# Decoder layer with routed experts: order of the work between the second attention and the routed tiles

## The diff under test

On TensorE, the shared function is split in two: the hidden products of group 0 come ahead of the first ranking, those of group 1 ahead of the turning of the second half's tokens, and each group's output products stay behind. Tokens 2 and 3 are turned before the first logits. The 45 offsets are loaded ahead of the last early shared group. On ScalarE the high part of w1 is made before the second half's deviations; on VectorE the low part follows the second half's even scaling, and the table of the tiles' experts is made in a function of its own, for the first half behind that low part. Two banks of PSUM change their use, and three waits with them.

```diff
--- before.py
+++ after.py
@@ -213,7 +213,7 @@
         spread_e = spare[:, 3 * B * ROUTED:3 * B * ROUTED + ROUTED * ROUTED].rearrange("p (e a) -> p e a", a=ROUTED)
         past = spare[:, 4 * B * ROUTED:]
         count_n, count_m = sb("count_n", [P, ROUTED], U32), sb("count_m", [P, ROUTED], U32)
-        begin, end = sb("begin", [P, ROUTED]), sb("end", [P, ROUTED])
+        begin, end = sb("begin", [P, ROUTED]), sb("end", [P, 2, ROUTED])
         var_e, shift3 = sb("var_e", [P, B]), sb("shift3", [P, B])
         dest_f, dest = sb("dest_f", [P, TOP_K, B]), sb("dest", [P, TOP_K, B], U32)
         tile_e = sb("tile_e", [1, ALL_TILES])
@@ -293,7 +293,7 @@
 
         S_BANK, QK_BANK, EVEN, ODD = 0, 4, 6, 7
         T_BANKS, L_BANKS = ((0, 1), (5, 6)), (2, 7)
-        COUNT_BANKS, ROW_BANKS = (1, 6), (3, 7)
+        COUNT_BANK, ROW_BANKS = 6, (5, 7)
 
         def heads_bank(b):
 
@@ -737,32 +737,31 @@
                 exp_tops(s - 1)
                 if s == 3:
                     deviations2(2, slice(LN2_FIRST, B))
-            copy_turned(0)
-            copy_turned(1)
+            for g in range(HALF_GROUPS):
+                copy_turned(g)
 
             copy_spec(GROUPS - 1)
             copy_ctx(GROUPS - 2)
             copy_values(GROUPS - 2)
-            copy_turned(2)
-            copy_turned(3)
             copy_mix(GROUPS - 2)
             exp_logits(0)
             exp_tops(GROUPS - 1)
 
             copy_ctx(GROUPS - 1)
             copy_mix(GROUPS - 1)
+            shared_silu(0)
             copy_values(GROUPS - 1)
+            w1_flat = w1_sb.rearrange("p n f -> p (n f)")[:, 0:W1_COLS]
+            act.wait_ge(w1_ready, 4)
+            nc.scalar.activation(w1_hi, w1_flat, ACT.Copy).then_inc(w1_split, 1)
             deviations(1)
-            shared_silu(0)
+            shared_silu(1)
             scale_odd(1)
             for g in range(HALF_GROUPS, GROUPS):
                 copy_turned(g)
             exp_logits(1)
-            for g in range(1, EARLY):
+            for g in range(2, EARLY):
                 shared_silu(g)
-            w1_flat = w1_sb.rearrange("p n f -> p (n f)")[:, 0:W1_COLS]
-            act.wait_ge(w1_ready, 4)
-            nc.scalar.activation(w1_hi, w1_flat, ACT.Copy).then_inc(w1_split, 1)
 
             def tile_slot(s):
                 if s.at_least(0):
@@ -1132,11 +1131,12 @@
                 b = slice(h * HALF, (h + 1) * HALF)
 
                 dve.wait_ge(ranked, 2 * (h + 1))
-                then(nc.vector.tensor_scalar(count_n[:], bank(COUNT_BANKS[h])[:, 0:ROUTED], float(P - 1), None, ALU.add))
+                then(nc.vector.tensor_scalar(count_n[:], bank(COUNT_BANK)[:, 0:ROUTED], float(P - 1), None, ALU.add))
                 then(nc.vector.tensor_scalar(count_m[:], count_n[:], 0xFFFF - (P - 1), None, ALU.bitwise_and))
                 then(nc.vector.tensor_tensor(spread_e, count_m[:].unsqueeze(1).broadcast_to([P, ROUTED, ROUTED]),
                                              before_e, ALU.mult))
                 then(nc.vector.tensor_reduce(begin[:], spread_e, AX_X, ALU.add))
+                nc.vector.tensor_tensor(end[:, h], begin[:], count_m[:], ALU.add)
 
                 then(nc.vector.tensor_tensor(
                     place[:, b], bank(ROW_BANKS[h])[:, 0:HALF * ROUTED].rearrange("p (b e) -> p b e", e=ROUTED),
@@ -1146,10 +1146,11 @@
                     then(nc.vector.tensor_reduce(dest_f[:, k, b], picks[k][:, b], AX_X, ALU.add))
                 nc.vector.tensor_copy(dest[:, :, b], dest_f[:, :, b]).then_inc(dest_ready, 1)
 
-                then(nc.vector.tensor_tensor(end[:], begin[:], count_m[:], ALU.add))
+            def tile_experts(h):
+
                 behind = past[0:1, 0:TILES * ROUTED].rearrange("p (j e) -> p j e", e=ROUTED)
                 tiles = tile_e[:, h * TILES:(h + 1) * TILES]
-                then(nc.vector.tensor_tensor(behind, end[0:1].unsqueeze(1).broadcast_to([1, TILES, ROUTED]),
+                then(nc.vector.tensor_tensor(behind, end[0:1, h].unsqueeze(1).broadcast_to([1, TILES, ROUTED]),
                                              tile_start[0:1].unsqueeze(2).broadcast_to([1, TILES, ROUTED]), ALU.is_le))
                 then(nc.vector.tensor_reduce(tiles, behind, AX_X, ALU.add))
                 then(nc.vector.tensor_scalar(tiles, tiles, float(ROUTED - 1), float(HID), ALU.min, ALU.mult))
@@ -1196,16 +1197,18 @@
             half_moments(1)
             scales3(1)
             scale_even(1)
+            dve.wait_ge(w1_split, 1)
+            nc.vector.tensor_tensor(w1_lo, w1_sb.rearrange("p n f -> p (n f)")[:, 0:W1_COLS], w1_hi.bitcast(F32), ALU.subtract)\
+                .then_inc(w1_split, 1)
+            tile_experts(0)
+            add_shared(0, 4)
             shift_logits(1)
-            add_shared(0, 4)
             choose(1)
             plan(1)
+            tile_experts(1)
             add_shared(1, 5)
             for g in range(2, EARLY):
                 add_shared(g, 4 + g % 2)
-            dve.wait_ge(w1_split, 1)
-            nc.vector.tensor_tensor(w1_lo, w1_sb.rearrange("p n f -> p (n f)")[:, 0:W1_COLS], w1_hi.bitcast(F32), ALU.subtract)\
-                .then_inc(w1_split, 1)
 
             def tile_slot(s):
                 dve.wait_ge(tile_turned, s.count(1))
@@ -1552,8 +1555,7 @@
                     pe.wait_ge(freq_ready, GROUPS)
                 if g == HALF_GROUPS:
 
-                    pe.wait_ge(tops, GROUPS * (2 * G))
-                    pe.wait_ge(ctx_o_ready, GROUPS)
+                    pe.wait_ge(dest_ready, 1)
                 pe.wait_ge(xr_odd_ready if g % 2 else xr_even_ready, (g // 2 + 1) * G)
                 if g % HALF_GROUPS >= 2:
                     pe.wait_ge(xrT_ready, back2 + 1)
@@ -1584,7 +1586,8 @@
                 pe.wait_ge(xrT_ready, (h + 1) * HALF_GROUPS)
                 if h == 0:
 
-                    pe.wait_ge(hats_ready, GROUPS)
+                    pe.wait_ge(tops, GROUPS * (2 * G))
+                    pe.wait_ge(ctx_o_ready, GROUPS)
                 else:
 
                     pe.wait_ge(logits_shifted, 2)
@@ -1596,17 +1599,20 @@
                                             start=False, stop=True, skip_group_check=True)
                 last.then_inc(ranked, 1)
                 for b in range(HALF):
-                    last = nc.tensor.matmul(bank(COUNT_BANKS[h])[:, 0:ROUTED], ones_h[:], half[:, b * ROUTED:(b + 1) * ROUTED],
+                    last = nc.tensor.matmul(bank(COUNT_BANK)[:, 0:ROUTED], ones_h[:], half[:, b * ROUTED:(b + 1) * ROUTED],
                                             start=(b == 0), stop=(b == HALF - 1))
                 last.then_inc(ranked, 1)
 
 
-            def shared(g, b):
+            def shared_hidden(g):
 
                 for m in range(SHARED):
                     for c in range(CH):
                         nc.tensor.matmul(bank(2 * m + c), w1_sb[:, ROUTED + m, c * P:(c + 1) * P],
-                                         xrT[:, bass.ds(g * GT, GT)], start=True, stop=True).then_inc(hidden_made, 1)
+                                         xrT[:, g * GT:(g + 1) * GT], start=True, stop=True).then_inc(hidden_made, 1)
+
+            def shared_out(g, b):
+
                 for m in range(SHARED):
                     for c in range(CH):
                         pe.wait_ge(hidden_ready, g * (SHARED * CH) + m * CH + c + 1)
@@ -1617,6 +1623,20 @@
                                                     w2_sb[:, ROUTED + m, c, :], start=(m == 0 and t == 0 and c == 0),
                                                     stop=(c == CH - 1), skip_group_check=True)
                 last.then_inc(shared_made, 1)
+
+            def shared(g, b):
+
+                shared_hidden(g)
+                shared_out(g, b)
+
+            pairs = [pe.alloc_register(f"w_offsets_{n}") for n in range(TILES)]
+            offsets = {}
+
+            def load_experts():
+
+                pe.wait_ge(plan_ready, 1)
+                for n in range(0, TILES, TILES // 3):
+                    pe.reg_load(pairs[n:n + TILES // 3], w_offset[0:1, n:n + TILES // 3])
 
             turn_spec(0)
             project_heads(B - G)
@@ -1641,45 +1661,47 @@
                 turn_mix(s - 2)
 
             cross(GROUPS - 3)
+            turn_tokens(2)
+            turn_tokens(3)
+            project_logits(0)
+            project_logits(1)
             turn_spec(GROUPS - 1)
             project_ctx(GROUPS - 2)
-            project_logits(0)
-            project_logits(1)
-            turn_tokens(2)
-            turn_tokens(3)
+            project_logits(2)
+            project_logits(3)
             project_values(GROUPS - 2)
             correlate(GROUPS - 1)
-            project_logits(2)
-            project_logits(3)
             turn_mix(GROUPS - 2)
 
             project_ctx(GROUPS - 1)
             cross(GROUPS - 2)
             pe.wait_ge(mixT_ready, GROUPS - 1)
             turn_mix(GROUPS - 1)
+            pe.wait_ge(w1_ready, 4)
```

(18 more changed lines are left out.)

## The computation

```python
def _ffn(xn, rw, W1, W2):
    ms = jnp.mean(xn * xn, axis=-1, keepdims=True)
    h = xn * jax.lax.rsqrt(ms + RMS_EPS) * rw
    return jax.nn.silu(h @ W1) @ W2
...
gates = jax.nn.softmax(xf @ router_w, axis=-1)
top_v, top_i = jax.lax.top_k(gates, TOP_K)
masked = jnp.zeros_like(gates).at[jnp.arange(N)[:, None], top_i].set(top_v)
masked = masked / (masked.sum(axis=-1, keepdims=True) + EPS)
routed = jax.vmap(lambda rw_, W1_, W2_: _ffn(xf, rw_, W1_, W2_))(rms_w, w1, w2)
routed_out = jnp.einsum('end,ne->nd', routed, masked)
shared = jax.vmap(lambda rw_, W1_, W2_: _ffn(xf, rw_, W1_, W2_))(rms_w_s, w1_s, w2_s).sum(0)
return (routed_out + shared).reshape(B, T, D)
...
x = x + _L0_ffn_ref(_layernorm(x, axis=-1), ...)
```

## Where the time went without the edit

| | before |
|---|---|
| median of 3 runs | 764.15 us (762.0 to 766.1) |
| the profiled execution: its time, its span | 765.56 us, 763.7 us |
| PE, PEld, DVE busy share | 85%, 73%, 70% |
| ACT, POOL busy share | 59%, 57% |
| PE busy and granted clock, 520 to 540 us | 11.46 of 20 us, 0.59 |
| PE busy and granted clock, 580 to 590 us | 2.36 of 10 us, 0.75 |
| PE busy and granted clock, 590 to 600 us | 2.58 of 10 us, 0.50 |

### Profiler output for the unedited kernel

One profiled execution on the slowest core, in us unless ns is written; L12 is line 12 of the kernel. 1 busy time (PEld: TensorE's weight loads), 2 busy tenths in 40 slices (PEclk: granted clock), 3 DMA queues, 4 the chain that ended last, 5 costly groups with the idle time before them and its releaser, 6 DMA issues.

```text
span 763.7 us, 25590 instructions
## 1 busy us (share of the span) xinstructions
PE 651.8 (85%) x9669; PEld 557.8 (73%) x9669; DVE 534.6 (70%) x1622; ACT 452.5 (59%) x1666; POOL 436.1 (57%) x401
## 2 busy tenths in 40 slices
PE   2668899999999999999986888975795799999970
PEld 1356788888888888888865776765573699999750
DVE  5958788888888888887874148886563466678322
ACT  3247887787887877877877546662542244444320
POOL 2644866686676776776752225540577750266474
PEclk9978999999999999999999899997798799999995
DMA  9870000000000000000000330000112243455432
GB/s 268 246 233 3 4 3 4 3 3 3 3 3 3 3 3 3 3 3 3 3 3 3 110 111 2 1 1 1 37 50 76 85 145 108 121 156 143 118 79 62
DMA packets 58613, 42.27 MB, mean 55 GB/s; under 512 B 5882, under 2 KB 53762, under 8 KB 58500
## 3 DMA queue, kind: packets, MB, share of 16 engines
q1 hardware_dynamic: 53952, 31.17, 14.3%
q0 software_dynamic: 4096, 8.40, 3.7%
q10 hardware_dynamic: 452, 1.13, 0.4%
HBM read 22.59 MB, written 18.09 MB: 53 GB/s over the span
## 4 chain that ended last, share of the span: by engine, by line
PE 65%; DVE 12%; issue 8%; POOL 7%; ACT 5%; DMA 2%; POOLq 0%; SPq 0%; DVEq 0%; ACTq 0%
PE banks L1339 8%; PE banks L1382 5%; PE banks L1722 5%; PE banks L1354 4%; PE banks L1294 4%; POOL arena_c L505 4%; PE banks L1397 4%; PE banks L1296 3%; PE banks L1295 3%; PE banks L1362 3%; PE banks L1705 3%; PE banks L1717 3%; PE banks L1405 2%; PE banks L1321 2%; PE banks L1322 2%
## 5 line engine op out<-in xcount | busy, mean ns | idle before, releaser
L561 ACT ACTIVATE arena_b<-banks,negmax 128x128 f32<-128x128 f32 (+1 forms) x512 | 168.6, 368 | 5.2 <-DVE negmax L918 5.1
L408 POOL TENSOR_TENSOR arena_a<-arena_a 128x1024 f32<-128x1024 f32 x64 | 153.0, 2391 | 32.6 <-DVE arena_a L902 32.6
L414 POOL TENSOR_TENSOR arena_b<-arena_b,rsums 128x384 f32<-128x384 f32 x128 | 103.5, 830 | 101.4 <-DVE rsums L928 101.4
L902 DVE TENSOR_TENSOR arena_a<-banks,tabs 128x1024 f32<-128x1024 f32 x128 | 150.4, 1214 | 5.8 <-PE banks L1296 5.5
L561 ACT ACTIVATION_READ_ACCUMULATOR arena_b<-banks,negmax 128x1 f32 x512 | 120.6, 236 | 0.0
L571 ACT ACTIVATE arena_b<-banks 128x384 f32<-128x384 f32 x128 | 56.9, 499 | 77.9 <-PE banks L1382 77.6
L505 POOL DMA_INDIRECT arena_c<-y_rows,dest x64 | 61.3, 958 | 71.0 <-DMA y_rows<-arena_a 46.6
L488 POOL DMA_INDIRECT x_rows<-arena_c,dest x64 | 65.0, 1016 | 32.1 <-issue 19.2
L772 ACT ACTIVATE arena_a<-banks 128x256 f32<-128x256 f32 x90 | 34.5, 384 | 78.5 <-PE banks L1722 60.5
L1339 PE MATMUL banks<-wo_sb,arena_c 128*128 128x128 f32 x512 | 67.8, 289 | 5.8 <-ACT arena_c L579 2.4
L1339 PEld LDWEIGHTS banks<-wo_sb,arena_c 128*128 128x128 f32 x512 | 63.1, 202 | 10.5 <-issue 7.9
(11 more groups left out here) (202 smaller groups left out, 1602.0 us busy)
## 6 DMA issues: line engine op xcount, KB each, us to landing
x_rows<-zeros SPq DMA_DIRECT2D x2, 2880.0 KB, 17.9
arena_a<-x_rows SPq DMA_DIRECT2D x30, 192.0 KB, 2.5
y_rows<-arena_a SPq DMA_DIRECT2D x30, 192.0 KB
xs<-in_x SPq DMA_DIRECT2D x4, 512.0 KB, 11.6
arena_b<-in_w SPq DMA_DIRECT2D x1, 2048.0 KB, 9.9
out_x<-xs SPq DMA_DIRECT2D x8, 256.0 KB, 2.4
x_rows<-arena_c,dest POOLq DMA_INDIRECT x64, 2.2
arena_c<-y_rows,dest POOLq DMA_INDIRECT x64, 2.5
```

The costliest lines, as they stand in the source:

```text
L408: nc.gpsimd.tensor_tensor(qkT[:, s % 2, a], parts[:, m % 2, 0], parts[:, m % 2, 1], ALU.add).then_inc(rope_done, 1)
L414: nc.gpsimd.tensor_tensor(blocks, blocks, rsums[:, t % 2, a].unsqueeze(2).broadcast_to([P, BLOCKS, HT]), ALU.mult)\
L561: last = nc.scalar.activation(probs[:, t % 2, a, stretch(n)], bank(S_BANK + a)[:, stretch(n)], ACT.Exp, bias=negmax[:, a, n:n + 1], accum_ ...
L902: nc.vector.tensor_tensor(parts[:, m % 2].rearrange("p u h (n t) -> p (u h) n t", t=2 * T)[:, two], raw.unsqueeze(1).broadcast_to([P, 2, G ...
```

## Forecast, written ahead of the run

Between 510 and 597 us no engine is full; engines wait for each other, and the tiles' start at 596.67 us sets everything later. Sum: -3.8 - 5.5 + 1.8 + 1.5 = -6.0 us, giving 758.2 us, range 753.5 to 762.5.

## Measured

New time over old: 0.9916, so faster.

The changed kernel takes 757.88 us (median of 6 runs, 756.69 to 758.66) against 763.96 us for the kernel before in the same runs: ratio 0.9916, 95% interval 0.9896 to 0.9936, 6.1 us faster by the medians. The profiled execution took 757.09 us with a span of 755.3 us.

A forecast was written before the change was run, and what follows sets the result against it.

The forecast's parts named there:

- The low half of w1 leaves the chain: VectorE ahead of the routed tiles: the 3.81 us low half moves into VectorE's 11.08 us wait before the second half's logits; -3.8 us.
- The second half's logits come 5.5 us earlier: Before the second choice: shared hidden products fill TensorE's 5.52 us wait, output products leave the path, table moves behind; -5.5 us.
- The forecast's strongest objection: ScalarE's activation and odd scaling hold the second logits; mid-queue loads cost more than 3.8 us; then it ends at 766 us.
- The lower clock after the choice: TensorE idles while experts are chosen, so the products after it run at the lower clock; some 1.5 us given back.
- The register loads, counted at 0: The offsets' loads move ahead of the last early shared group but stay in TensorE's own queue; counted as 0 us.
- 1.8 us for the lower clock behind them: After the register loads TensorE's hidden products run at the lower clock, 5.38 against 3.60 us; 1.8 us given back.
- nothing to overlap: The moved register loads, about 2 us after the plan is there, were said to run beside no other work; counted 0.
- The 9.78 us in which nothing shown was awaited: Stretch ahead of the first routed tile, given to the three register loads of the 45 offsets, the only code there.
- Tiles and tail only shift: The routed tiles and the tail behind move with the -6.0 us sum, with no change of their own counted.

## Review

### Why the prediction was right in its size and wrong in its parts

The change made the kernel 6.1 us faster, 763.96 to 757.88 us, where 758.2 us was forecast. The main cause is that the low half of w1 (3.81 us of VectorE, right ahead of the tiles) moved into VectorE's wait for the second half's logits. Alone it gave 2.5 us (ratio 0.9967), and with it alone undone the whole change kept 0.9 us or nothing (ratio 0.9988). The rest of the gain can be had in two ways. With the first half's table of tile experts (1.9 us of VectorE, ahead of the second half's scaling) moved too, and TensorE's order and register loads as before, the kernel took 758.40 us, ratio 0.9917. With the table left in its place, and TensorE's new order and register loads, it took 759.03 us, ratio 0.9922. The whole change has 0.9916, so the two ways don't add up.

Stages below are counted from a point on TensorE, at about 510 us, up to which the code of all kernels is the same (the cross products of group 5).

- **The low half of w1 leaves the chain, 3.8 us.** Right. In the changed trace the subtraction runs at 540.64 to 544.5, and VectorE still waits 5.81 us behind it. Alone it was worth 2.5 to 2.8 us, and undone in the changed kernel 5.5 to 6 us. The latter is more than its length, as TensorE then stands 4.58 us ahead of the tiles and starts them at the lower clock.
- **The second half's logits come 5.5 us earlier, mostly by the new order of the shared products and the turning.** This is the step that failed, in size and in cause. They came 3.2 us earlier (2.6 in a second profile of the same program). With TensorE's order put back they came just as early (44.39 us, against 43.76 and 44.41 in two profiles of the changed program, and 46.98 before). With the table alone put back they came at 46.46, and with TensorE's old order the table's move brought them from 47.43 to 44.36. So the table brought them forward, for which the forecast had counted about 2 us of VectorE, and beside it the new order nothing. The order did start ScalarE's scaling of the odd groups 2.4 us earlier (32.08 instead of 34.53 us). But TensorE then waited 2.04 us for that scaling and 1.45 us for ScalarE's copy, and ran the turning and the logits' products at a granted clock of 0.57 to 0.51 (545 to 556 us), which used the 2.4 us up. The forecast's strongest objection had ScalarE hold the logits at their old time; ScalarE was part of it, the lower clock the other.
- **The lower clock after the choice, 1.5 us.** Right: 1.6 us, 5.28 us for the hidden products instead of 3.68 (5.68 in the second profile). It took back what was left of the new order's gain: in two kernels with the old order the second ranking starts at 53.78 and 54.22 us, with the new one at 52.56 and 53.44, and the hidden products behind it take 3.68 us.
- **The register loads, counted at 0, and 1.8 us for the lower clock behind them.** The 1.8 was right: 5.46 instead of 3.60 us, 1.9 us. The 0 was mis-sized: TensorE stood 7.84 us instead of 9.78. In the code the loads wait for the plan, which is there at 568.73 us, and for the second shared add, which ends at 569.32, while products until 571.76 us are still running; "nothing to overlap" had overlooked them. The 1.9 us hidden and the 1.9 us of lower clock cancel. With the loads alone put back behind the last shared group the kernel took 759.41 us, 0.8 to 1.5 us more and not clear of the noise.
- **The 9.78 us in which nothing shown was awaited are the register loads.** Right, and at first only argued. With 15 of the 45 registers loaded the standing still disappeared and the kernel took 749.54 us, 8.3 us less than the changed kernel. This also says what 7.84 us of the changed kernel still are.
- **Tiles and tail only shift.** Missed by 1.2 us: from the first tile to the end it took 165.84 us instead of 167.03, as the tiles no longer start at the lower clock. The three profiles whose first w1 product took 0.38 us, and whose tiles waited for no rows, have 165.2 to 165.8 us. The five with 0.57 to 0.58 us have 167.0 to 168.6. That goes together in these profiles; no run changed the clock alone.

So the size was met by luck, as errors of opposite sign nearly cancelled: 2.3 us too much for the logits, against 1.9 us of loads hidden and 1.2 us of a start at full clock that were not counted. What stays open: whether the new order gives anything beside the table's move (760.09 us with the order put back, 2 us more with overlapping intervals, though the kernel with old order and old place of the loads shows no loss), and why the table, worth 2.1 to 2.7 us at the logits, cost only 1.2 us when put back alone.

### What to carry to other kernels

Work that stands last before a stage, and whose inputs are long there, goes into the longest wait of its own engine; here two such moves on VectorE were enough for the whole gain, 6 us, and beside them the reordering of TensorE gave nothing that the noise of about 2 us lets see. Filling one wait of TensorE opens another if a second engine (here ScalarE) sets the pace, and in the changed kernel each new idle stretch cost 1.6 to 1.9 us on the next group's products at the lower clock: count the waits that an order opens along with the one that it fills. A time that the profile calls issue is worth a run that does a third of what the code has there: it was worth 8.3 us here, and moving it only 0.8 to 1.5 us, within the noise.

### What the hardware showed that was not expected

Loads of registers are dear, and run behind products that are still under way. From the end of what they waited for to the first tile lie 9.78 us in the kernel before (the low half's end at 586.89 to 596.67) and 9.76 us in the changed kernel with the loads put back (the last shared add's end at 580.53 to 590.29), for 45 registers: 217 ns each, if nothing else lies in it. The Trainium skill's page "Runtime: NRT & Kernel Launch", section "Instruction fetch mechanics", gives about 200 ns a register, in bulk too; the page has it for loads from HBM, and these registers are loaded from SBUF. Taken over as an estimate it makes 9 us, and the trace comes near it. With 15 registers nothing of it was seen: in that kernel the second shared add ended at 569.34 us, the products ahead were busy until 572.20 us and the next began at 572.30 us, so the 15 took 3.0 us or less.

The low half of w1 stretches one of GpSimd's scatters. GpSimd's timeline of the changed kernel, where the subtraction on VectorE runs from 540.64 for 3.88 us:

```profile
540.42 0.97 POOL L488 DMA_INDIRECT x_rows<-arena_c,dest  x1 [0.30 <-issue]
541.69 3.68 POOL L488 DMA_INDIRECT x_rows<-arena_c,dest  x1 [0.30 <-issue]
545.67 0.97 POOL L488 DMA_INDIRECT x_rows<-arena_c,dest  x1 [0.31 <-issue]
```

The scatter takes 3.68 us instead of 0.97 and ends 0.9 us after the subtraction. With the subtraction put back behind the shared groups no scatter of the first half took over 1.2 us, and one of the second half's, beside the subtraction, took 3.97; in the kernel before it was one of the second half's too, with 3.52 us. The Trainium skill's page "SBUF — State Buffer", section "SBUF: two separate sides", has VectorE and GpSimd share a pair of ports that one of them holds for a whole instruction, also when VectorE reads two inputs from SBUF, as this subtraction does, and GpSimd's instruction reads SBUF; the stretched scatter agrees. In its new place it belongs to the first half, whose rows the first tiles need, 2.7 us later. It cost nothing, as the registers were still being loaded; with a third of the loads the first tile did wait 1.57 us for these rows.
